# Attention: the negated maxima turned in one transpose of thirty-two rows, and placed by eight transfers

### Which function is being tuned?

```python
scores = jnp.einsum('bhqd,bhkd->bhqk', q, k) * scale + bias[None]
attn = jax.nn.softmax(scores, axis=-1)
out = jnp.einsum('bhqk,bkhd->bqhd', attn, v)
```

### What does the change do?

The maxima of all four query tiles, 32 columns, are turned in one transpose to 32 rows of 128 columns. The copy takes these 32 rows. Since a query tile's maxima are now in rows of their own, each tile and half of the partitions needs its own transfer: eight in place of two, each of 4 rows by 128 columns, written twice. The semaphore's counts follow.

```diff
+MAX_IN = 16 * 2 * TB
-        max_t = sb("max_t", [2 * MAX_ROWS, 2, T], F32R)
+        max_t = sb("max_t", [2 * MAX_ROWS * TB, 2, P], F32R)
...
                     for par in range(2):
                         rows = slice(par * HALF_P + M_ROWS, par * HALF_P + S_ROWS)
-                        sp.dma_start(qa[rows, b % 2, g].bitcast(F32),
-                                     max_t[MAX_ROWS * par:MAX_ROWS * (par + 1), s % 2].bitcast(F32).unsqueeze(1).to_broadcast([MAX_ROWS, PAIR, T])).then_inc(max_in[s % 2], 16)
+                        for qt in range(TB):
+                            r = (2 * qt + par) * MAX_ROWS
+                            sp.dma_start(qa[rows, b % 2, g, :, qt * P:(qt + 1) * P].bitcast(F32),
+                                         max_t[r:r + MAX_ROWS, s % 2].bitcast(F32).unsqueeze(1).to_broadcast([MAX_ROWS, PAIR, P])).then_inc(max_in[s % 2], 16)
...
-                    for qt in range(TB):
-                        ins = pe.transpose(misc[0:2 * MAX_ROWS, qt * P:(qt + 1) * P],
-                                           neg_max[:, s % 2, qt].rearrange("p a c h -> p (a c h)").bitcast(F32), m.ident[:])
-                    return ins
+                    return pe.transpose(misc[0:2 * MAX_ROWS * TB, 0:P], neg_max[:, s % 2].rearrange("p q a c h -> p (q a c h)").bitcast(F32), m.ident[:])
...
-                        pe.wait_ge(max_in[s % 2], 32 * (s // 2 + 1))
+                        pe.wait_ge(max_in[s % 2], MAX_IN * (s // 2 + 1))
...
-                            act.wait_ge(max_in[s % 2], 32 * (s // 2))
-                        nc.scalar.copy(max_t[:, s % 2], misc[0:2 * MAX_ROWS]).then_inc(misc_free, 1)
+                            act.wait_ge(max_in[s % 2], MAX_IN * (s // 2))
+                        nc.scalar.copy(max_t[:, s % 2], misc[0:2 * MAX_ROWS * TB, 0:P]).then_inc(misc_free, 1)
```

### What does the profiler show before the change?

One profiled execution on the slowest core, in us unless ns is written; L12 is line 12 of the kernel. 1 busy time (PEld: TensorE's weight loads), 2 busy tenths in 40 slices (PEclk: granted clock), 3 DMA queues, 4 the chain that ended last, 5 costly groups with the idle time before them and its releaser, 6 DMA issues.

```text
span 990.1 us, 17716 instructions
## 1 busy us (share of the span) xinstructions
PE 903.0 (91%) x6852; PEld 619.3 (63%) x6852; DVE 635.6 (64%) x1097; ACT 562.9 (57%) x837; POOL 342.6 (35%) x351
## 2 busy tenths in 40 slices
PE   4289999999898999999879998899989799999997
PEld 4133344444658999999753443334444699999997
DVE  7578989998450111111597784788869679866685
ACT  2138877778242323323324785676757577777883
POOL 7696664000001223222240402300102537867541
PEclk9559999999788999999986998999999999999999
DMA  7879482501449999997673526343002457778875
GB/s 263 180 216 221 107 198 71 97 4 63 167 170 404 366 338 346 331 348 266 160 197 67 133 46 119 120 86 69 4 23 88 139 164 219 221 232 235 276 209 146
DMA packets 57223, 176.03 MB, mean 178 GB/s; under 512 B 8480, under 2 KB 30368, under 8 KB 44416
## 3 DMA queue, kind: packets, MB, share of 16 engines
q1 hardware_dynamic: 40928, 139.26, 46.9%
q0 software_dynamic: 13008, 29.37, 10.9%
q10 hardware_dynamic: 3216, 6.43, 1.8%
HBM read 133.48 MB, written 40.50 MB: 176 GB/s over the span
## 4 chain that ended last, share of the span: by engine, by line
PE 36%; DVE 10%; ACT 3%; issue 2%; POOL 1%; DMA 0%; ACTq 0%; POOLq 0%; DVEq 0%
PE ps_ring L1852 8%; PE ps_out L880 6%; PE ps_ring L861 5%; PE ps_misc L1884 3%; PE ps_out L1884 3%; DVE a_row_max L1138 3%; PE ps_ring L846 3%; PE ps_misc L773 1%; PE ps_misc L736 1%; PE ps_misc L719 1%; PE ps_misc L711 1%; ACT a_probs L1007 1%; ACT e_hr L1805 1%; DVE x_res L1046 1%; ACT e_hf L1807 0%
## 5 line engine op out<-in xcount | busy, mean ns | idle before, releaser
L1138 DVE TENSOR_REDUCE a_row_max<-ps_ring 128x2 f32<-128x1024 f32 x256 | 308.3, 1222 | 73.6 <-PE ps_ring L846 72.2
L1007 ACT ACTIVATE a_probs<-ps_ring 128x1024 f32<-128x1024 f32 x256 | 261.3, 1023 | 104.4 <-PE ps_ring L861 101.9
L880 PE MATMUL ps_out<-a_probs,a_vaug 128*32 128x256 f32 x2048 | 168.2, 402 | 2.0 <-ACT a_out_sb L1013 1.3
L846 PE MATMUL ps_ring<-a_ka,a_qa 52*128 52x512 f32 (+1 forms) x512 | 123.3, 483 | 29.9 <-DMA a_ka<-scratch_k_scr 18.8
L861 PE MATMUL ps_ring<-a_qa,a_ka 56*128 56x512 f32 (+1 forms) x512 | 132.7, 515 | 3.6 <-DVE a_row_max L1138 3.1
L1440 ACT ACTIVATE e_hid<-ps_ring,e_wts 128x128 f32<-128x128 f32 x184 | 52.3, 370 | 116.9 <-PE ps_ring L1528 55.5
L861 PEld LDWEIGHTS ps_ring<-a_qa,a_ka 56*128 56x128 f32 (+1 forms) x512 | 49.4, 189 | 97.0 <-issue 68.4
L846 PEld LDWEIGHTS ps_ring<-a_ka,a_qa 52*128 52x128 f32 (+1 forms) x512 | 52.8, 204 | 63.4 <-ACT a_probs L1007 21.3
L880 PEld LDWEIGHTS ps_out<-a_probs,a_vaug 128*32 128x32 f32 x2048 | 41.0, 109 | 79.8 <-issue 75.5
L1528 PEld LDWEIGHTS ps_ring<-e_xst,e_wts 128*128 128x128 f32 x736 | 88.1, 196 | 2.1 <-issue 1.0
L1528 PE MATMUL ps_ring<-e_xst,e_wts 128*128 128x128 f32 x736 | 88.3, 280 | 0.6 <-DVE e_xst L1609 0.6
(11 more groups left out here) (316 smaller groups left out, 1373.5 us busy)
## 6 DMA issues: line engine op xcount, KB each, us to landing
a_probs<-in_w SPq DMA_DIRECT2D x32, 1024.0 KB
e_wts<-in_w SPq DMA_DIRECT2D x23, 1156.0 KB
e_wts<-in_w SPq DMA_DIRECT2D x23, 1024.0 KB
a_qa<-scratch_q_scr SPq DMA_DIRECT2D x28, 384.0 KB, 8.9
a_ka<-scratch_k_scr SPq DMA_DIRECT2D x28, 384.0 KB, 7.3
scratch_q_scr<-a_qst POOLq DMA_DIRECT2D x36, 256.0 KB, 3.4
scratch_k_scr<-a_kst POOLq DMA_DIRECT2D x9, 512.0 KB, 11.8
scratch_q_scr<-a_qst SPq DMA_DIRECT2D x12, 256.0 KB, 3.4
```

The costliest lines, as they stand in the source:

```text
L846: ins = pe.matmul(to[:, par], qa[rows, b % 2, g, p, qt * P:(qt + 1) * P], ka[rows, b % 2, g, p], start=True, stop=True)
L880: ins = pe.matmul(m.ps_out[VW * h:VW * (h + 1), cols], vaug[:, b % NV, kc, HG * g + h], probs[:, t % 3, h, cols], start=(kc == 0 and half ...
L1007: nc.scalar.activation(probs[:, t % 3, 2 * half:2 * half + 2], unit("s", n), ACT.Exp, scale=HD ** -0.5).then_inc(exp_done, 1)
L1138: dve.tensor_reduce(row_max[:, s % 3, qt, :, p], unit("m", n), AX.X, ALU.max).then_inc(mx_read, 1)
```

### How long did it take before?

| | before |
|---|---|
| time, median of 3 runs | 992.95 us (992.78 to 998.3) |
| profiled execution, span | 990.1 us |
| PE busy | 903.0 us (91%) |
| DVE busy | 635.6 us (64%) |
| ACT busy | 562.9 us (57%) |
| PE / DVE / ACT busy, 150 to 200 us | 50.00 / 45.95 / 38.77 us |
| granted clock, 150 to 200 us | 1.00 |
| transposes of job "m" | 128 of 273 ns (median) |
| copies to `max_t` | 32 of 571 ns (median) |
| issues of `max_t` to `qa` | 64 of 642 ns (median) |

### What happened to the run time?

The edit cost 1.5% of the run time.

The changed kernel takes 1004.08 us (median of 6 runs, 1001.69 to 1012.71) where the kernel before takes 992.12 us (6 runs, 985.67 to 998.3). The ratio is 1.0149, with a 95% interval of 1.0115 to 1.0183: slower, by about 12 us.

A forecast was written before the change was run, and what follows sets the result against it. Attention was taken as bound by a loop of TensorE scores and ScalarE exponentials, not one engine. Savings of 8 to 10 us at most over 32 slots, counted as 6 us with the eight transfers just fitting, gave 987 us, range 979 to 1002.

The forecast's parts named there:

- which leaves 3.0 us ... So they should just fit: In the attention slot read, the last of eight transfers starts at 182.6 us, the scores needing the rows at 185.66.
- The issue: Eight transfer issues in place of two per slot: two took 1.35 us, eight would take about 5.4 us.
- The two landings that the prediction held against the 3.0 us: Landings into the tile of the rows: shortest 2.3 us, median 8.0 us, set against the time left for the last transfer.
- The saving: Per attention slot, fewer transposes and a shorter copy, 0.33 us each, not additive, move the exponential forward 0.25 to 0.33 us.
- The second layer: Other work holds parts of this layer and the first slots, so 6 us was counted, not 8 to 10 over 32 slots.
- The rival that was named: Last transfer lands in over 3 us or behind a large load: 1 us stall per slot, about 1019 us; slower-by-over-1% chance 0.24.

### Why was the prediction wrong?

The prediction was 987 us, 979 to 1002; the kernel takes 1004.08 us and is 1.5% slower than the kernel before.

*The main cause* is that the negated maxima (the rows that the second scores wait for) go to their place in eight transfers in place of two. Put alone into the kernel before, with its four transposes and its long copy, the eight cost 16 us (1006.46 against 990.25 us), nearly all of it in the first attention layer, which grew from 182.40 to 197.67 us. Where the DMA engines are full, the last of the eight lands too late, and TensorE waits: in the changed kernel 8.81 us in the first slot (a slot is the work of one batch and four heads, 16 to a layer) and 2.00 us in the seventh.

*The step that failed* is "which leaves 3.0 us ... So they should just fit": the time from the issue of the last transfer to the scores that need it was held to be long enough for its landing. The issue was sized rightly: 5.4 us for eight, 5.43 measured. The landing was not. The 3.0 us were read from one slot at 177 us, in which little else is to land just then. In such quiet slots the rows do fit, with no wait or one of up to 0.2 us: at 208.13 us, 2.33 us after the last issue ended, the scores of the changed kernel began without a wait. In the first slot the last transfer landed about 9.5 us after its issue ended, with GpSimd's six loads of constant rows (64 KB each) among the eight, at a DMA share of about 1 (1.03 from 60 to 67.5 us). That it is mostly these loads was tested: with them issued some 11 us later the first slot's wait fell to 2.26 us, and 4.27 us arose in the second slot, where they now stood. The two landings that the prediction held against the 3.0 us, 2.3 us at the shortest and 8.0 in the median, are none of these transfers': they are those of loads into the same tile, and the profile gives no landing for transfers of the maxima. So the 2.3 us proved nothing for them, and that the rows fit in quiet slots was in part luck.

The Trainium skill, page "DMA: Bandwidth & Descriptors", section "Queues, rings and completion order", says that each DMA engine takes turns between the queues that have work for it, one packet at a time. The trace agrees in that a small transfer from SyncE's queue is held up by loads of GpSimd's queue: 8.81 us of wait in the first slot with both there, 2.26 us with those loads gone. No run here shows which engines the transfers used, nor the packets' turns.

*The saving was right where it was read.* The prediction counted 0.25 to 0.33 us a slot from three transposes and a shorter copy; quiet slots went from 11.66 to 11.33 us. Nearly all of it comes from the transposes: with eight transfers, the short copy and four transposes a quiet slot took 11.60 us. With the change kept whole in the first layer and four transposes in the second, the kernel took 997.9 us, some 8 to 9 us better than with the transfers alone. Its first layer was 8.2 us shorter (189.47 against 197.67 us). The saving is part of that, 0.32 us in each quiet slot; the rest lies in slots with waits, whose lengths differ between executions.

*The second layer was taken wrongly.* The prediction let the saving run there too, a little smaller. It turned into a loss: with four transposes put back there alone, the kernel's time fell from 1.0149 (1.0115 to 1.0183) to 1.0081 (1.0058 to 1.0105) times that of before, by about 6 us. The granted clock went with it. The changed kernel's mean clock over the execution was 0.911 to 0.930 (6 runs), that of the four kernels with four transposes there, the kernel before among them, 0.930 to 0.949. How one transpose lowers the clock is not shown. In the ninth slot of that layer VectorE lets TensorE go on 1.43 us after the transposes began, with one transpose as with four. In the profiled execution of the changed kernel TensorE worked for 0.28 us of that and waited, and the granted clock then went from 1.00 to 0.50 for about 13 us; in the kernel before it worked for 0.60 us, and the clock stayed. But in the execution with the constant rows moved it also worked for 0.28 us and waited, and the clock stayed at 1.00. And with four transposes there the clock fell too in one execution, four slots later.

The Trainium skill, page "TensorE: Matmul & The Clock Gate", section "HAM oscillation — how this bites in real kernels", describes matmuls that start at the lower clock because a wait for data came before them. The trace agrees for the wait of 2.00 us in the seventh slot (clock 1.00 ahead of it, 0.50 behind it, and a next slot of 16.40 us against 12.28 before). How long the lower clock lasts varies: with the same first layer and a wait of 2.54 us there, in the execution with four transposes in the second layer alone, the next slot took 11.99 us.

*The rival that was named* had the right direction and the wrong shape: it let every slot wait 1 us, 1019 us in all. It was two long waits where the DMA engines were full, and the clock, and not a toll on each slot.

What stays open: the size of the second layer's loss varies from run to run. One execution with one transpose and the constant rows moved took only 989.6 us, with a second layer of 219.48 us, the shortest of the seven kernels profiled, and a mean clock of 0.943; three others of that kernel were at 0.917 to 0.922. And whether two transfers with one transpose would have won was not settled: the only such form that was run needed four copies, and its slots were 12.29 us long.

### What carries over to other kernels?

When a change splits a small transfer into many, look for the slot in which the DMA engines are fullest, not for a typical one, and ask which other queue's loads will be issued between the first and the last piece. A slack that holds in 27 of 32 slots (the trace has five waits for the rows of over 0.3 us) is lost in the others, and each long wait may also bring a stretch at half the clock behind it. Before a landing is held against such a slack, look whether the figure is that of the transfer in question or that of others into the same tile. Work taken from an engine that is then held up by another engine gains nothing at that place: the scores of the ninth slot began 1.43 us after the transposes with one as with four. Of the clock, compare many runs: single executions of the same code fell at different places.

### What did the runs show of the hardware that was not expected?

- Eight transfers of 4 KB each from SBUF to SBUF were issued in 5.4 us. One issue took 0.64 us whether the pieces were 2 KB or 512 bytes long: 642 ns before, 637 ns after (medians). In the first slot the last took about 9.5 us more to land, while loads of another queue were under way.
- Three transposes more in the second layer, 0.33 us of TensorE's work per slot (0.61 less 0.28), went with a higher mean clock of the execution: 0.931 to 0.943 in 11 runs with them, 0.911 to 0.930 in 6 runs without. By what way is open.
- Four copies of 32 x 128 from PSUM on ScalarE took 1.06 us, one of 8 x 512 took 0.57 us, one of 32 x 128 alone 0.25 us: the same 512 columns in four pieces cost nearly twice as much.
